# Rectification and square as separate steps, one semaphore per chunk position, and a new order of steps on every engine

## Chip, cores and metric

The kernel runs on one core of a Trainium2 chip. The metric is the device time of one execution in microseconds. Three executions of the kernel before took 266.01 to 266.58 us, median 266.3.

## What is computed

```python
# x: (8, 256, 512); ctx_2048 is v; weights of the FFN are 512 x 2048
k = layernorm(x)
# weighted running average over 256 tokens, per channel (WKV), v = ctx_2048
x = x + tanh(g_xattn) * wkv(time_decay, time_first, k, v)
h = layernorm(x)
gate = bit_linear(h, w_gate)          # 512 -> 2048
up = bit_linear(h, w_up)              # 512 -> 2048
a = up * square(relu(gate))
a = a * rsqrt(mean(a * a) + 1e-6) * subln_weight
x = x + tanh(g_ffn) * bit_linear(a, w_down)   # 2048 -> 512
# bit_linear: activations rounded to 127 steps of each row's largest magnitude,
# weights rounded to -1, 0, 1 times their mean magnitude
```

## The kernel before

The eight batches go through the kernel one after another, each as two slices of 128 tokens (s = 0, 1). The five engines have their instructions written out by hand, one function per step and engine, and one list of calls per engine; nothing plans the order at run time. Engines meet at semaphores. A list has a part written out for the first batch, where the weights are also made ternary, a loop over n = 1 to 5 that works on batches n - 1 to n + 3 at once, and a part written out for batches 5 to 7.

The WKV part of a batch: `ln1_stats` (VectorE) and `rstd1` (GpSimd) give mean and scale, `exp_k` (ScalarE) the exponentials, `turn_exp` (TensorE) transposes them, `times_v`, `scan` and `numer_denom` (VectorE) run the recurrence along the tokens, `invert_denom` (ScalarE) takes the reciprocal as logarithm and exponential, `divide` (GpSimd) multiplies, `turn_y` transposes back, and `residual` adds to x. All of these run two to three batches ahead of the FFN.

The FFN part: `ln2_center`, `ln2_square`, `rstd2`, `ln2_max`, `ln2_scale_max`, `ln2_scale_recip`, `ln2_scale_set` and `ln2_quant` normalise and round a slice; `turn_xq` (L378, the transposes at L392) and `evict_xq` (L608) bring it to the layout of the products. `gate_up` (L395) computes one chunk of 512 of the 2048 columns: four products for gate (L405), four for up (L413). The chunks are numbered g = 8 n + 4 s + j. The three PSUM banks `ps_gu` go round: gate takes bank 2g mod 3 and up bank 2g + 1 mod 3. So a gate product waits for `act_done` of chunk g - 2, whose up bank it takes, and an up product for `relu_done` of chunk g - 1, whose gate bank it takes. `relu_square` (L635) reads the gate bank into `relu_sq[:, j % 2]` (L640), waits for that, and squares in place (L642). `act_chunk` on VectorE (L877) multiplies the up bank by the square (L887). `act_g_chunk` on GpSimd (L1266) multiplies by the weight `subln` (L1278); `sum_squares` (ScalarE, L644), `rstd3`, `abs_max`, `q_max`, `q_recip`, `q_set` find the scale, and `quant` (L1302) rounds a slice. `turn_q` (L417, at L431) transposes half of it at a time into `ps_q`, `evict_q` (L615) copies it out, `down` (L434, at L445) does 16 products into `ps_out`, and `final` adds to the output.

`ps_xq`, where `turn_xq` writes, is the first part of `ps_q`. So `turn_q` waits for `evict_xq` (L426), and `turn_xq` for `evict_q` (L384, L388).

The weights come as twelve parts of 1 MB, four for each of gate, up and down. For each part some engine sums magnitudes (`weight_abs`); when four sums of a matrix are done, `weight_total` (TensorE) and `weight_scale` (VectorE) give its scale; then each part is rounded (`weight_round`) and clipped (`weight_ternary`), on ScalarE, VectorE or GpSimd as the lists say. `gate_up_scale` (L998) combines the scales of gate and up in two tiny steps (L1001, L1003). SyncE's queue (L313 to L333) issues all loads in order; `load_v_again(b)` waits for `y_done` of batch b - 2, `load_x_again(b)` for the residual of batch b - 3, and the last two parts of down for the gate parts whose space they take.

The last slice of all has steps of its own (`last_act_g`, `sum_last_squares`, `quant_last`, `down_last`), which cut its chain into smaller pieces.

## Time and profile before

| | |
|---|---|
| median of three executions | 266.3 us |
| the profiled execution's own time | 266.34 us |
| its span in the profile | 264.5 us |
| TensorE busy (products) | 211.7 us, 80% |
| VectorE busy | 230.3 us, 87% |
| ScalarE busy | 234.4 us, 89% |
| GpSimd busy | 208.1 us, 79% |
| granted clock of TensorE | 0.994 of full on average |
| chain that ended last | TensorE 51%, GpSimd 17%, VectorE 10%, issue 8%, DMA 6%, ScalarE 5% |

The profile is one execution. Its times count from the start of the span. A row of the time line gives start, length, engine, line of the kernel, operation, output and inputs with their shapes, how many instructions are merged, and in brackets the idle time of the engine before it with what ended that. The length of an instruction is longer than the distance to the next one's start, as neighbours overlap; distances are read from start to start.

### The profile page before, as it was taken

The page shows a single profiled execution, that of the slowest core. Times are in us where ns is not written, and L with a number is a line of the kernel's source. Part 1 is how long each engine was busy: PE and PEld are TensorE (multiplying, and loading weights), DVE is VectorE, ACT ScalarE, POOL GpSimd, SP SyncE. Part 2 cuts the span into 40 slices and gives each one's busy share as a digit, 9 for nine tenths or more (in the row PEclk, how much of TensorE's full clock was granted, in tenths as well). Part 3 has the DMA queues.
Part 4 walks back from the last instruction along what each step waited for, and adds up shares of the span by engine and source line. Part 5 has one row for each costly group of instructions (what it writes and reads, how often), then busy time and mean ns, then how long its engine had stood idle before and what let it go on. Part 6 is the DMA issues. An engine that isn't in the chain of part 4 may idle for free.

```text
span 264.5 us, 4102 instructions
## 1 busy us (share of the span) xinstructions
PE 211.7 (80%) x1238; PEld 110.9 (42%) x1238; DVE 230.3 (87%) x378; ACT 234.4 (89%) x375; POOL 208.1 (79%) x282
## 2 busy tenths in 40 slices
...
GB/s 226 393 387 387 392 353 381 112 161 1 0 0 0 121 41 79 9 114 45 76 18 102 70 53 40 83 40 0 40 2 41 0 4 1 79 2 0 0 79 82
DMA packets 15638, 26.54 MB, mean 100 GB/s; under 512 B 897, under 2 KB 5377, under 8 KB 15489
## 3 DMA queue, kind: packets, MB, share of 16 engines
...
q8 instruction: 10, 0.16, 0.3%
...
q14 instruction: 12, 0.09, 0.1%
...
## 4 chain that ended last, share of the span: by engine, by line
PE 51%; POOL 17%; DVE 10%; issue 8%; DMA 6%; ACT 5%; SPq 1%; DVEq 0%; POOLq 0%; ACTq 0%
PE ps_out L445 16%; PE ps_gu L405 13%; PE ps_gu L413 13%; DMA stage_a<-w_gate_t 6%; POOL stage_b L1278 4%; PE ps_turn_q L431 3%; DVE stage_b L887 2%; POOL wu L1323 2%; POOL ratio L1260 2%; DVE out_sb L965 2%; PE ps_y L375 2%; POOL stage_b L1315 1%; POOL wg L1323 1%; DVE ps_wkv L819 1%; DVE am L854 1%
## 5 line engine op out<-in xcount | busy, mean ns | idle before, releaser
L1278 POOL TENSOR_TENSOR stage_b<-stage_b,subln_b 128x512 f32<-128x512 f32 x63 | 79.6, 1276 | 0.7 <-issue 0.2
L405 PE MATMUL ps_gu<-wg,xq_t 128*128 128x512 bf16 x256 | 67.9, 389 | 9.6 <-DVE stage_b L887 5.6
L413 PE MATMUL ps_gu<-wu,xq_t 128*128 128x512 bf16 x256 | 67.4, 387 | 3.4 <-POOL wu L1323 3.4
L445 PE MATMUL ps_out<-wd,stage_q 128*128 128x512 f16 x240 | 54.6, 379 | 1.2 <-ACT stage_q L622 0.7
L887 DVE TENSOR_TENSOR stage_b<-ps_gu,relu_sq 128x512 f32<-128x512 f32 x64 | 43.5, 683 | 8.5 <-ACT relu_sq L642 7.7
L642 ACT ACTIVATE relu_sq<-relu_sq 128x512 f32<-128x512 f32 x64 | 40.4, 631 | 2.0
L640 ACT ACTIVATE relu_sq<-ps_gu 128x512 f32<-128x512 f32 x64 | 37.5, 585 | 3.6 <-PE ps_gu L405 3.6
L413 PEld LDWEIGHTS ps_gu<-wu,xq_t 128*128 128x128 bf16 x256 | 25.3, 99 | 35.1 <-POOL wu L1323 4.0
L405 PEld LDWEIGHTS ps_gu<-wg,xq_t 128*128 128x128 bf16 x256 | 23.5, 100 | 35.1 <-issue 7.1
L828 DVE TENSOR_TENSOR_SCAN hist<-decay_row,ps_wkv 128x1024 f32<-128x1024 f32 x16 | 36.5, 2280 | 0.2
L892 DVE TENSOR_REDUCE am<-stage_b 128x1 f32<-128x2048 f32 x15 | 34.2, 2279 | 2.4 <-POOL stage_b L1278 2.3
L622 ACT ACTIVATE stage_q<-ps_turn_q 128x1024 f16<-128x1024 f16 x31 | 31.3, 1009 | 4.3 <-PE ps_turn_q L431 4.2
L445 PEld LDWEIGHTS ps_out<-wd,stage_q 128*128 128x128 f16 x240 | 22.9, 98 | 28.1 <-ACT stage_q L622 1.7
L1309 POOL TENSOR_SCALAR stage_q<-stage_b,s 128x2048 f16<-128x2048 f32 x15 | 29.6, 1976 | 2.7 <-DVE s L956 1.8
L1260 POOL TENSOR_TENSOR ratio<-ratio 128x1024 f32<-128x1024 f32 x8 | 18.9, 2364 | 12.3 <-ACT ratio L632 12.3
L646 ACT ACTIVATE trash<-stage_b 128x2048 bf16<-128x2048 f32 x15 | 28.5, 1898 | 0.0
L366 PE MATMUL ps_wkv<-ident,e_tok 128*128 128x128 f32 x64 | 11.6, 312 | 14.1 <-ACT e_tok L585 9.4
L839 DVE SCALAR_TENSOR_TENSOR ratio<-ps_wkv,bonus,hist 128x512 f32<-128x512 f32 x32 | 22.4, 743 | 0.1
L431 PEld LDWEIGHTS ps_turn_q<-ident,stage_q 128*128 128x128 f16 x248 | 16.3, 98 | 7.6 <-issue 0.6
L431 PE MATMUL ps_turn_q<-ident,stage_q 128*128 128x128 f16 x248 | 18.9, 219 | 0.0
L628 ACT ACTIVATE ratio<-ratio,d_scale 128x256 f32<-128x256 f32 x32 | 14.5, 496 | 1.3 <-DVE ratio L839 1.1
L848 DVE SCALAR_TENSOR_TENSOR x<-ps_y,tanh_g,x_in 128x512 f32<-128x512 f32 x16 | 12.0, 749 | 3.4 <-PE ps_y L375 2.9
...
## 6 DMA issues: line engine op xcount, KB each, us to landing
...
```

The lines of the kernel that those rows point to most:

```text
L405: last = pe.matmul(gate_bank(g)[:, :], xq_t[:, b.parity, k, s * P:(s + 1) * P], wg[:, k, j * CH:(j + 1) * CH], start=(k == 0), stop=(k == ...
L413: last = pe.matmul(up_bank(g)[:, :], xq_t[:, b.parity, k, s * P:(s + 1) * P], wu[:, k, j * CH:(j + 1) * CH], start=(k == 0), stop=(k == KT ...
L431: last = pe.transpose(ps_q[:, i, :], q16[:, s, m * P:(m + 1) * P], ident16[:, :])
L445: last = pe.matmul(ps_out[:, :], q_t[:, s, m, :], wd[:, m, :], start=(m == 0), stop=(m == IT - 1))
L622: sc.activation(q_t[:, s, h * IT // 2:(h + 1) * IT // 2, :], ps_q[:, :, :], ACT.Copy, bias=-ROUND16)\
L640: sc.activation(relu_sq[:, j % 2, :], gate_bank(g)[:, :], ACT.Relu).then_inc(relu_done, 1)
L642: sc.activation(relu_sq[:, j % 2, :], relu_sq[:, j % 2, :], ACT.Square).then_inc(square_done, 1)
L828: ve.tensor_tensor_scan(hist[:, half, 1:], decay_row[:, half, :, :, :].rearrange("p i k t -> p (i k t)"), ps_wkv[:, :, :].rearrange("p i c ...
L887: ve.tensor_tensor(act[:, s, j * CH:(j + 1) * CH], up_bank(g)[:, :], relu_sq[:, j % 2, :], ALU.mult).then_inc(act_done, 1)
L892: ve.tensor_reduce(am3[:, s:s + 1], act_g[:, s, :], AX_X, ALU.max, apply_absolute_value=True)\
L1278: pool.tensor_tensor(act_g[:, s, c], act[:, s, c], subln_b[:, c], ALU.mult).then_inc(act_g_done, 1)
L1309: pool.tensor_scalar(q16[:, s, :], act_g[:, s, :], s2[:, s:s + 1], ROUND16, ALU.mult, ALU.add)\
```

## The change

`relu_square` on ScalarE becomes `relu` and `square`, two functions that the list calls apart. `square_done` becomes four semaphores, one for each position j of a chunk in its slice, so that squares need not come in the order of chunks; `act_chunk` waits for that of its own j. GpSimd gets a `square` too, and takes the one of batch 6, slice 1, chunk 0. `sum_last_squares` waits also for the sum of batch 7, slice 0. In the loop `ln2_center` of slice 0 goes from GpSimd to ScalarE and that of slice 1 the other way. The lists of all engines, SyncE's loads and stores among them, are in a new order, and the passes over the weights are dealt out anew among ScalarE, VectorE and GpSimd: VectorE rounds parts (0,1), (2,3) and (2,0) instead of five, ScalarE rounds four parts instead of three and takes seven sums as before, GpSimd rounds five instead of four. What each step computes stays.

The diff, cut to its core (indented less than in the file):

```diff
 gate_ready = sem("gate_ready")
 up_ready = sem("up_ready")
 relu_done = sem("relu_done")
-square_done = sem("square_done")
+square_done = [sem(f"square_done{j}") for j in range(NCH)]
 act_done = sem("act_done")
 act_g_done = sem("act_g_done")
...
 load_x(Batch(0))
 load_v(Batch(0))
 load_x(Batch(1))
+load_w(0, 2)
+load_w(0, 1)
 load_w(0, 0)
 load_w(0, 3)
-load_w(0, 1)
-load_w(0, 2)
+load_w(1, 3)
+load_v(Batch(1))
+load_w(1, 2)
+load_x(Batch(2))
 load_w(1, 1)
-load_w(1, 3)
-load_w(1, 2)
 load_w(1, 0)
-load_v(Batch(1))
-load_x(Batch(2))
+load_w(2, 1)
+load_w(2, 0)
+load_w(2, 3)
+load_w(2, 2)
 load_subln()
 load_x_again(Batch(3))
-load_w(2, 2)
-load_w(2, 3)
-load_w(2, 1)
+load_v_again(Batch(3))
 load_v_again(Batch(2))
-load_w(2, 0)
...
 turn_y(Batch(0), 0)
 turn_y(Batch(0), 1)
 weight_total(1)
+turn_exp(Batch(1), 1)
 turn_xq(Batch(0), 0)
-turn_exp(Batch(1), 1)
 gate_up(Batch(0), 0, 0)
 gate_up(Batch(0), 0, 1)
+weight_total(2)
+turn_y(Batch(1), 0)
+turn_xq(Batch(0), 1)
 gate_up(Batch(0), 0, 2)
-turn_y(Batch(1), 0)
-weight_total(2)
 turn_y(Batch(1), 1)
-turn_xq(Batch(0), 1)
 gate_up(Batch(0), 0, 3)
 gate_up(Batch(0), 1, 0)
 turn_exp(Batch(2), 0)
...
 turn_exp(Batch(2), 1)
 turn_xq(Batch(1), 0)
 gate_up(Batch(0), 1, 3)
+turn_q(Batch(0), 0, 0)
 gate_up(Batch(1), 0, 0)
-turn_q(Batch(0), 0, 0)
-gate_up(Batch(1), 0, 1)
-turn_q(Batch(0), 0, 1)
-down(Batch(0), 0)
-gate_up(Batch(1), 0, 2)
-gate_up(Batch(1), 0, 3)
-turn_xq(Batch(1), 1)
-turn_y(Batch(2), 0)
-turn_exp(Batch(3), 0)
-gate_up(Batch(1), 1, 0)
-turn_q(Batch(0), 1, 0)

 for n in range(1, B - 2):
-    prev, b, nxt, third, fourth = Batch(n - 1), Batch(n), Batch(n + 1), Batch(n + 2), Batch(n + 3)
+    prev, b, nxt, third = Batch(n - 1), Batch(n), Batch(n + 1), Batch(n + 2)
+    turn_q(prev, 0, 1)
+    gate_up(b, 0, 1)
+    down(prev, 0)
+    gate_up(b, 0, 2)
+    turn_exp(third, 0)
+    turn_y(nxt, 0)
+    turn_xq(b, 1)
+    gate_up(b, 0, 3)
+    gate_up(b, 1, 0)
     turn_y(nxt, 1)
+    turn_q(prev, 1, 0)
     gate_up(b, 1, 1)
     turn_q(prev, 1, 1)
     gate_up(b, 1, 2)
     down(prev, 1)
+    gate_up(b, 1, 3)
+    turn_exp(third, 1)
     turn_xq(nxt, 0)
-    turn_exp(third, 1)
-    gate_up(b, 1, 3)
+    turn_q(b, 0, 0)
     gate_up(nxt, 0, 0)
-    turn_q(b, 0, 0)
-    gate_up(nxt, 0, 1)
-    turn_q(b, 0, 1)
-    down(b, 0)
-    gate_up(nxt, 0, 2)
-    turn_xq(nxt, 1)
-    gate_up(nxt, 0, 3)
-    turn_y(third, 0)
-    if n < B - 3:
-        turn_exp(fourth, 0)
-    gate_up(nxt, 1, 0)
-    turn_q(b, 1, 0)
-
+
+turn_q(Batch(5), 0, 1)
+gate_up(Batch(6), 0, 1)
+down(Batch(5), 0)
+gate_up(Batch(6), 0, 2)
+turn_xq(Batch(6), 1)
+turn_y(Batch(7), 0)
+gate_up(Batch(6), 0, 3)
+gate_up(Batch(6), 1, 0)
 gate_up(Batch(6), 1, 1)
+turn_y(Batch(7), 1)
+turn_q(Batch(5), 1, 0)
 gate_up(Batch(6), 1, 2)
 turn_q(Batch(5), 1, 1)
 gate_up(Batch(6), 1, 3)
+turn_xq(Batch(7), 0)
 down(Batch(5), 1)
-turn_xq(Batch(7), 0)
-turn_y(Batch(7), 1)
 gate_up(Batch(7), 0, 0)
 gate_up(Batch(7), 0, 1)
 turn_q(Batch(6), 0, 0)
 gate_up(Batch(7), 0, 2)
+turn_q(Batch(6), 0, 1)
 gate_up(Batch(7), 0, 3)
-turn_q(Batch(6), 0, 1)
+turn_xq(Batch(7), 1)
 down(Batch(6), 0)
-turn_xq(Batch(7), 1)
...
-def relu_square(b, s, j):
+def relu(b, s, j):
     g = NCH * (SL * b.n + s) + j
     sc.wait_ge(gate_ready, g + 1)
     if not (b.n == 0 and s == 0 and j < 2):
         sc.wait_ge(act_done, g - 1)
     sc.activation(relu_sq[:, j % 2, :], gate_bank(g)[:, :], ACT.Relu).then_inc(relu_done, 1)
-    sc.wait_ge(relu_done, g + 1)
-    sc.activation(relu_sq[:, j % 2, :], relu_sq[:, j % 2, :], ACT.Square).then_inc(square_done, 1)
+
+def square(b, s, j):
+    sc.wait_ge(relu_done, NCH * (SL * b.n + s) + j + 1)
+    sc.activation(relu_sq[:, j % 2, :], relu_sq[:, j % 2, :], ACT.Square).then_inc(square_done[j], 1)

 def sum_squares(b, s):
     sc.wait_ge(act_done, NCH * (SL * b.n + s) + NCH)
...
 def sum_last_squares(i):
     c = last_parts[i]
     sc.wait_ge(act_done, NCH * SL * B - 2 + i)
+    sc.wait_ge(sumsq_done, SL * B - 1)
     sc.activation(trash[:, c], act[:, 1, c], ACT.Square, accum_out=sumsq_part[:, i:i + 1])\
         .then_inc(last_square_step, 1)
...
-weight_round(0, 0)
 ln2_square(Batch(0), 0)
-weight_abs(1, 0)
-weight_ternary(0, 0)
+weight_ternary(0, 1)
+invert_denom(Batch(1), 0)
+ln2_center(Batch(0), 1)
+weight_round(1, 0)
+ln2_quant(Batch(0), 0)
+exp_k(Batch(2))
+evict_xq(Batch(0), 0)
 ln2_square(Batch(0), 1)
-weight_round(0, 1)
-ln2_quant(Batch(0), 0)
-weight_ternary(0, 1)
-evict_xq(Batch(0), 0)
-invert_denom(Batch(1), 0)
-weight_ternary(1, 2)
-relu_square(Batch(0), 0, 0)
-relu_square(Batch(0), 0, 1)
+weight_round(1, 1)
 invert_denom(Batch(1), 1)
+relu(Batch(0), 0, 0)
+relu(Batch(0), 0, 1)
 weight_abs(2, 1)
-relu_square(Batch(0), 0, 2)
-weight_abs(2, 0)
+square(Batch(0), 0, 1)
+square(Batch(0), 0, 0)
 ln2_quant(Batch(0), 1)
-exp_k(Batch(2))
-ln2_center(Batch(1), 0)
+weight_round(2, 1)
 evict_xq(Batch(0), 1)
-relu_square(Batch(0), 0, 3)
+relu(Batch(0), 0, 2)
+ln2_square(Batch(1), 0)
...
 for n in range(1, B - 2):
     prev, b, nxt, third = Batch(n - 1), Batch(n), Batch(n + 1), Batch(n + 2)
-    relu_square(b, 0, 0)
     evict_q(prev, 0, 0)
+    relu(b, 0, 0)
     sum_squares(prev, 1)
+    square(b, 0, 0)
     evict_q(prev, 0, 1)
-    relu_square(b, 0, 1)
     invert_denom(nxt, 1)
+    relu(b, 0, 1)
+    exp_k(third)
+    square(b, 0, 1)
     ln2_quant(b, 1)
-    relu_square(b, 0, 2)
-    exp_k(third)
+    relu(b, 0, 2)
+    square(b, 0, 2)
     evict_xq(b, 1)
-    relu_square(b, 0, 3)
-    relu_square(b, 1, 0)
+    relu(b, 0, 3)
+    ln2_center(nxt, 0)
+    square(b, 0, 3)
+    relu(b, 1, 0)
     ln2_square(nxt, 0)
+    square(b, 1, 0)
     evict_q(prev, 1, 0)
-    relu_square(b, 1, 1)
+    relu(b, 1, 1)
     sum_squares(b, 0)
     evict_q(prev, 1, 1)
+    relu(b, 1, 2)
+    square(b, 1, 1)
     invert_denom(third, 0)
+    square(b, 1, 2)
     ln2_quant(nxt, 0)
-    relu_square(b, 1, 2)
+    relu(b, 1, 3)
+    square(b, 1, 3)
     evict_xq(nxt, 0)
-    ln2_center(nxt, 1)
-    relu_square(b, 1, 3)
     ln2_square(nxt, 1)

-relu_square(Batch(6), 0, 0)
 evict_q(Batch(5), 0, 0)
+relu(Batch(6), 0, 0)
 sum_squares(Batch(5), 1)
 evict_q(Batch(5), 0, 1)
+square(Batch(6), 0, 0)
 invert_denom(Batch(7), 1)
-relu_square(Batch(6), 0, 1)
 ln2_quant(Batch(6), 1)
-relu_square(Batch(6), 0, 2)
+relu(Batch(6), 0, 1)
+relu(Batch(6), 0, 2)
+square(Batch(6), 0, 1)
+square(Batch(6), 0, 2)
 evict_xq(Batch(6), 1)
-relu_square(Batch(6), 0, 3)
-relu_square(Batch(6), 1, 0)
+ln2_center(Batch(7), 0)
+relu(Batch(6), 0, 3)
+square(Batch(6), 0, 3)
...
 sum_squares(Batch(6), 1)
-relu_square(Batch(7), 0, 0)
-relu_square(Batch(7), 0, 1)
+relu(Batch(7), 0, 0)
+ln2_center(Batch(7), 1)
+square(Batch(7), 0, 0)
 ln2_square(Batch(7), 1)
+relu(Batch(7), 0, 1)
+square(Batch(7), 0, 1)
 evict_q(Batch(6), 0, 0)
-relu_square(Batch(7), 0, 2)
-relu_square(Batch(7), 0, 3)
+relu(Batch(7), 0, 2)
+ln2_quant(Batch(7), 1)
 evict_q(Batch(6), 0, 1)
-ln2_quant(Batch(7), 1)
+square(Batch(7), 0, 2)
+relu(Batch(7), 0, 3)
+square(Batch(7), 0, 3)
 evict_xq(Batch(7), 1)
 sum_squares(Batch(7), 0)
-relu_square(Batch(7), 1, 0)
-relu_square(Batch(7), 1, 1)
+relu(Batch(7), 1, 0)
+square(Batch(7), 1, 0)
+relu(Batch(7), 1, 1)
+square(Batch(7), 1, 1)
 evict_q(Batch(6), 1, 0)
-relu_square(Batch(7), 1, 2)
+relu(Batch(7), 1, 2)
+square(Batch(7), 1, 2)
 evict_q(Batch(6), 1, 1)
-relu_square(Batch(7), 1, 3)
+relu(Batch(7), 1, 3)
+square(Batch(7), 1, 3)
 sum_last_squares(0)
-evict_q(Batch(7), 0, 0)
 sum_last_squares(1)
 sum_last_squares(2)
+evict_q(Batch(7), 0, 0)
 evict_q(Batch(7), 0, 1)
...
 def act_chunk(b, s, j):

     g = NCH * (SL * b.n + s) + j
-    ve.wait_ge(square_done, g + 1)
+    ve.wait_ge(square_done[j], SL * b.n + s + 1)
     ve.wait_ge(up_ready, g + 1)
...
 numer_denom(Batch(0), 1)
-weight_abs(0, 1)
 weight_scale(0)
 weight_abs(1, 3)
+times_v(Batch(1), 0)
+scan(Batch(1), 0)
+ln1_stats(Batch(2))
 residual(Batch(0), 0)
-weight_abs(1, 2)
+weight_round(0, 1)
 ln2_max(Batch(0), 0)
+numer_denom(Batch(1), 0)
+weight_abs(1, 0)
 residual(Batch(0), 1)
-times_v(Batch(1), 0)
+weight_scale(1)
+gate_up_scale()
 ln2_scale_max(Batch(0), 0)
+times_v(Batch(1), 1)
 ln2_scale_recip(Batch(0), 0)
+ln2_scale_set(Batch(0), 0)
+scan(Batch(1), 1)
+numer_denom(Batch(1), 1)
 ln2_max(Batch(0), 1)
-weight_scale(1)
-scan(Batch(1), 0)
-ln2_scale_set(Batch(0), 0)
-numer_denom(Batch(1), 0)
-ln1_stats(Batch(2))
...
 for n in range(1, B - 2):
     prev, b, nxt, third, fourth = Batch(n - 1), Batch(n), Batch(n + 1), Batch(n + 2), Batch(n + 3)
-    act_chunk(b, 0, 1)
     abs_max(prev, 1)
     q_max(prev, 1)
     q_recip(prev, 1)
+    final(prev, 0)
     q_set(prev, 1)
+    act_chunk(b, 0, 1)
+    times_v(third, 0)
+    residual(nxt, 0)
     act_chunk(b, 0, 2)
-    final(prev, 0)
-    residual(nxt, 0)
-    times_v(third, 0)
+    scan(third, 0)
     act_chunk(b, 0, 3)
+    numer_denom(third, 0)
+    act_chunk(b, 1, 0)
     ln2_max(nxt, 0)
-    act_chunk(b, 1, 0)
-    scan(third, 0)
-    ln2_scale_max(nxt, 0)
-    ln2_scale_recip(nxt, 0)
-    numer_denom(third, 0)
-    act_chunk(b, 1, 1)
-    ln2_scale_set(nxt, 0)
-    abs_max(b, 0)
-    q_max(b, 0)
-    final(prev, 1)
-    q_recip(b, 0)
-    residual(nxt, 1)
-    q_set(b, 0)
-    act_chunk(b, 1, 2)
-    times_v(third, 1)
-    ln2_max(nxt, 1)
     if n < B - 3:
         ln1_stats(fourth)
+    abs_max(b, 0)
+    act_chunk(b, 1, 1)
+    q_max(b, 0)
+    ln2_scale_max(nxt, 0)
+    q_recip(b, 0)
+    ln2_scale_recip(nxt, 0)
+    q_set(b, 0)
+    ln2_scale_set(nxt, 0)
+    final(prev, 1)
+    act_chunk(b, 1, 2)
+    residual(nxt, 1)
+    times_v(third, 1)
     act_chunk(b, 1, 3)
+    ln2_max(nxt, 1)
     scan(third, 1)
     ln2_scale_max(nxt, 1)
+    numer_denom(third, 1)
     ln2_scale_recip(nxt, 1)
-    numer_denom(third, 1)
     ln2_scale_set(nxt, 1)
     act_chunk(nxt, 0, 0)
...
+final(Batch(6), 0)
+act_chunk(Batch(7), 1, 3)
 last_abs_max(0)
-act_chunk(Batch(7), 1, 3)
+last_abs_max(1)
+add_last_squares()
+final(Batch(6), 1)
 last_act_g()
-final(Batch(6), 1)
-add_last_squares()
-last_abs_max(1)
 last_abs_max(2)
 last_max_of_parts()
 q_max(Batch(7), 1)
...
+def square(b, s, j):
+    pool.wait_ge(relu_done, NCH * (SL * b.n + s) + j + 1)
+    pool.tensor_tensor(relu_sq[:, j % 2, :], relu_sq[:, j % 2, :], relu_sq[:, j % 2, :], ALU.mult)\
+        .then_inc(square_done[j], 1)
+
 def rstd3(b, s):
...
```

## Rows read from the trace of the kernel before

**Rows 1.** Busy time per stretch; stretches start at `down` products: length, then each engine

```profile
76.72:104.06 27.34, 25.54 (x155) 13.16 (x153) 26.39 (x41) 26.19 (x44) 25.30 (x35) 1.00 0.18 58
104.06:130.09 26.03, 25.15 (x156) 13.25 (x153) 24.87 (x43) 25.25 (x44) 23.38 (x33) 1.00 0.18 62
...
182.15:207.24 25.09, 24.97 (x156) 13.22 (x154) 23.88 (x41) 24.31 (x44) 22.23 (x30) 1.00 0.06 22
207.24:264.50 57.26, 51.97 (x327) 27.74 (x324) 36.63 (x66) 42.38 (x68) 41.26 (x56) 1.00 0.08 29
```

**Rows 2.** Time line of TensorE through one batch of the repeated part

```profile
130.09 3.62 PE L445 MATMUL ps_out<-wd,stage_q 128*128 128x512 f16 x16
133.54 1.03 PE L405 MATMUL ps_gu<-wg,xq_t 128*128 128x512 bf16 x4
...
135.27 0.39 PE L392 MATMUL ps_turn_q<-ident,z 128*128 128x128 f16 x4
135.49 1.03 PE L405 MATMUL ps_gu<-wg,xq_t 128*128 128x512 bf16 x4
...
139.82 0.61 PE L431 MATMUL ps_turn_q<-ident,stage_q 128*128 128x128 f16 x8
140.26 0.61 PE L375 MATMUL ps_y<-ident,ratio 128*128 128x128 f32 x4
140.71 1.03 PE L405 MATMUL ps_gu<-wg,xq_t 128*128 128x512 bf16 x4
...
153.93 1.04 PE L405 MATMUL ps_gu<-wg,xq_t 128*128 128x512 bf16 x4 [0.77 <-DVE stage_b L887]
```

**Rows 3.** Time line of ScalarE (ACT) in the same batch

```profile
132.37 0.89 ACT L628 ACTIVATE ratio<-ratio,d_scale 128x256 f32<-128x256 f32 x2
...
135.77 1.50 ACT L585 ACTIVATE e_tok<-x_in,nb,r 128x512 f32<-128x512 f32 x2
...
139.16 0.60 ACT L640 ACTIVATE relu_sq<-ps_gu 128x512 f32<-128x512 f32 x1 [0.26 <-PE ps_gu L405]
139.78 0.63 ACT L642 ACTIVATE relu_sq<-relu_sq 128x512 f32<-128x512 f32 x1
140.32 0.61 ACT L599 ACTIVATE trash<-z 128x512 bf16<-128x512 f32 x1
...
143.00 1.89 ACT L646 ACTIVATE trash<-stage_b 128x2048 bf16<-128x2048 f32 x1
```

**Rows 4.** Time line of all engines while the weights come in

```profile
11.01 1.91 ACT L657 ACTIVATE wg<-stage_a 128x2048 bf16<-128x2048 f32 x1 [1.72 <-DMA stage_a<-w_gate_t]
...
30.01 1.91 ACT L657 ACTIVATE wu<-stage_b 128x2048 bf16<-128x2048 f32 x1 [0.92 <-DMA stage_b<-w_up_t]
...
33.44 0.16 DVE L982 RECIPROCAL w_inv<-w_mean 128x1 f32<-128x1 f32 x1
...
38.47 1.97 POOL L1315 TENSOR_SCALAR stage_b<-stage_b,w_inv 128x2048 f32<-128x2048 f32 x1
...
38.68 1.76 DVE L1001 TENSOR_TENSOR c_gu<-w_mean 128x1 f32<-128x1 f32 x1
```

**Rows 5.** Time line of TensorE ahead of the repeated part

```profile
68.72 0.40 PE L392 MATMUL ps_turn_q<-ident,z 128*128 128x128 f16 x4 [2.19 <-ACT z L605]
...
74.03 0.62 PE L431 MATMUL ps_turn_q<-ident,stage_q 128*128 128x128 f16 x8
```

**Rows 6.** Time line of TensorE in the end

```profile
209.46 1.90 PE L445 MATMUL ps_out<-wd,stage_q 128*128 128x512 f16 x8 [0.34 <-ACT stage_q L622]
...
238.90 0.39 PE L392 MATMUL ps_turn_q<-ident,z 128*128 128x128 f16 x4
239.98 1.04 PE L405 MATMUL ps_gu<-wg,xq_t 128*128 128x512 bf16 x4 [0.69 <-ACT xq_t L612]
...
252.76 3.63 PE L445 MATMUL ps_out<-wd,stage_q 128*128 128x512 f16 x16 [0.46 <-DVE out_sb L965]
```

**Rows 7.** Page, costliest groups: GpSimd's multiplication of one chunk

```profile
L1278 POOL TENSOR_TENSOR stage_b<-stage_b,subln_b 128x512 f32<-128x512 f32 x63 | 79.6, 1276 | 0.7 <-issue 0.2
```

209 lines of the change are left out of this document (108 added, 101 removed).

## The prediction

> **What bounds the kernel now.** I first cut the span at the starts of the `down` products and read each engine's busy time per stretch [rows 1]. Between two `down(b, 0)` of the repeated part lie 26.03 us; in them TensorE is busy 25.15, ScalarE 25.25, VectorE 24.87 and GpSimd 23.38 us. No engine is idle for long: a gain needs a better fit of all four, and an order that costs one of them half a microsecond per batch costs the kernel as much, five times over. The first stretch is longer (27.34), the last one of the repeated part shorter (25.09), and the end takes 57.26.
>
> Next I read TensorE's own line through one batch [rows 2]. From start to start a `down` lasts 3.45 (130.09 to 133.54), a `gate_up` 1.73 (133.54 to 135.27), a `turn_xq` 0.22, a `turn_y` 0.45 and a `turn_q` 0.44. Eight `gate_up`, two `down`, four `turn_q`, four float32 turns and two `turn_xq` are 13.84 + 6.90 + 1.76 + 1.80 + 0.44 = 24.7 us. So TensorE stands still for 1.3 us per batch; the largest piece is 0.77 in front of the gate product at 153.93, whose bank VectorE's `act_chunk` had not read.
>
> Then ScalarE's line [rows 3]. The rectification at 139.16 is followed by its square at 139.78, 0.62 later, while the square is followed by an unrelated step 0.54 later although it is the longer instruction (0.63 against 0.60). The 0.54 is its length less 0.09 of overlap; a rectification with an unrelated step behind it would take 0.60 less 0.09, about 0.51. The dependence costs 0.11.
>
> Last I read the weights' part [rows 4, 5] and the end [rows 6], in time order, for what ends each wait.
>
> **The change part by part.**
>
> *Splitting rectification and square.* In the repeated part six of the eight pairs get another step between them: 6 x 0.11 = 0.66 us less on ScalarE per batch; its queue, 26.0 now with some 0.5 of waits in it, needs 24.7. The same split puts long steps ahead of a square: 1.89 us of `sum_squares` (1.89 long, the reading of the sum overlapping its neighbours) ahead of `square(b,0,0)`, and the 1.41 us of `exp_k` (1.50 long as a pair) ahead of `square(b,0,1)` [rows 3]. `act_chunk` waits for that square, and the gate product two chunks later waits for `act_chunk`. The semaphore per position j adds no instruction. The two `ln2_center` of a batch trade engines, 0.7 us each way, at nothing.
>
> *The repeated order on TensorE.* It now runs `turn_xq(nxt,0)`, `turn_q(b,0,0)`, `gate_up(nxt,0,0)`. `turn_q` writes the bank that holds the transposed xq and so waits for `evict_xq`. Before, one float32 turn and two products lay between, and nothing waited. The price is in the tail, where the next product waits for the same eviction: `turn_xq` starts at 238.90, the product at 239.98 [rows 6], so 1.08 from start to start less 0.22 of work, a hole of 0.85 per batch. Against it stands the 0.77 hole and most of the other 0.5, if the order hides them.
>
> I walked the new order once round, with the moment of `turn_q(prev,0,0)` as zero. TensorE: `gate_up(b,0,0)` 0.44, `turn_q` 2.17, `gate_up(b,0,1)` 2.6, `down` 4.34, `gate_up(b,0,2)` 7.8, two turns, `turn_xq` 10.4, `gate_up(b,0,3)` 10.6. ScalarE: `evict_q` 0.6 to 1.5, rectification 2.06, `sum_squares` 3.95, square 4.5, `evict_q` 5.4, one `invert_denom` of four 0.4 us steps 7.0, rectification 7.5, `exp_k` 8.9, square 9.45. So `act_chunk(b,0,1)` runs at 9.6 and frees its bank at 10.3, 0.3 ahead of `gate_up(b,0,3)`. VectorE waits 0.7 there and has that slack. The rest of the round stays clear by 0.2 to 1.0 us: `quant(b,0)` ends 1.0 before `turn_q(b,0,0)`, `evict_xq(nxt,0)` can start as soon as its transposes are done. The round is 24.7 + 0.85 + about 0.15 of small waits = **25.7 us** against 26.03. The unknown has two ends: nothing but the 24.7 of work (a hole is fully hidden), and 26.8 (the hole comes on top of the 26.03 now). I take 25.7, as it is near the hole of [rows 6] and the slacks are positive. From `down(1,0)` at 104.06 to `down(5,0)` at 207.24 are 103.2 now; four rounds are 102.8: **-0.4**. The gain is small because the short round of 25.09 has no `ln1_stats` and gains nothing from being bound by TensorE.
>
> *The first stretch.* `scan`, `numer_denom` and the last weight passes on VectorE now stand ahead of `down(0,0)` rather than behind it, so the 27.34 becomes 25.7 and 0.3 of late steps (`divide(2)` is fed 0.4 later than in a round): 26.0, **-1.3**. Ends: 25.7 and 27.34.
>
> *The weights.* Here every queue changes, SyncE's too. The first weight part landed at 11.0 and the eighth at 30.0 [rows 4]: 2.7 us for each, all of 1 MB. Now `load_v(1)` and `load_x(2)` go ahead of the last two parts of `up`, so its last part lands near 32.7, and VectorE, not ScalarE, takes its absolute sum, from 32.9 to 35.2. The scale of `up`, set at 33.44 before [rows 4], comes at 36.6: 3.0 late. What gains: the scale of `gate` comes earlier, because all four sums run on ScalarE as the parts land. The first `gate_up` starts later than now, near 42. Then it gets back: up weights ready at 42.5, 45.4, 47.3 and 51.8, and behind `gate_up(0,0,2)` near 52 stalls such as the 2.19 us for `ln2_quant` at 68.72 [rows 5] are mostly closed, since `residual`, `quant` and the passes on `down`'s weights stand earlier. `turn_q(0,0,0)` waits for `quant(0,0)`, which my walk ends at 71.2, against 74.03 [rows 5]. Ends for the entry: 71.2, and 77.0 (below).
>
> One instruction needs a price of its own. `gate_up_scale` moves ahead of `ln2_scale_max(0,0)` and of `times_v(1,1)`. Its first step, one element per partition, took 1.76 us at 38.68, and ended as GpSimd's rounding of 38.47 ended (40.44) [rows 4]; its neighbour of the same size took 0.16. In the new order both wait for the same scale and start together, so I take 1.76 rather than 0.16: about 1.0 of it reaches VectorE's later steps, and `turn_q(0,0,0)` comes at 72.2, `down(0,0)` at 76.6 against 76.72: **-0.1**. The Trainium skill, "SBUF — State Buffer", section "Who interferes with whom", has it that a VectorE instruction with two inputs in SBUF contends with a GpSimd instruction that reads SBUF, one blocking the other until it has ended. By that rule the step always pays when GpSimd's rounding started first, which speaks against moving it forward; by a price of 0.16 the sum would be 1.0 lower. The trace agrees with the rule (1.76 against 0.16).
>
> `load_v_again(3)` now stands ahead of `load_v_again(2)` in SyncE's queue and waits for `divide(1)`. That ends near 50, both parts land by 56, and `times_v(2,0)` is due at 61: nothing, unless `divide(1)` ends after 55.
>
> *The end.* `turn_xq(7,1)` now runs ahead of `down(6,0)`, which covers its eviction: -0.85; `turn_xq(7,0)` likewise goes ahead of `down(5,1)`, -0.4; the 0.34 before the second half of `down(5,0)` at 209.46 [rows 6] goes too. Against this: `gate_up(6,0,3)` waits 0.5 for `square(6,0,1)`, which now stands behind two rectifications; one square moves to GpSimd, 1.28 there by its multiplication of the same shape [rows 7] against 0.63 on ScalarE [rows 3], hidden behind `gate_up(6,1,1)`; `evict_q(7,0,0)` moves behind the last two sums of squares, and its `turn_q` waits 0.6 where it now waits on nothing, though the wait for `final(6,1)` (0.46, [rows 6]) lies in the same place. `last_act_g` moves behind `final(6,1)`, +0.6 on a chain with 1 us to spare. The walk gives 56.1 from `down(5,0)` to the end against 57.26: **-1.1**. Ends: +0.7 (if nothing is covered) and -1.8.
>
> **Sum:** -0.1 - 1.3 - 0.4 - 1.1 = -2.9. The profiled execution took 266.34 with a span of 264.5, so 263.4; the median is 266.3, the same to 0.04.
>
> **The rivals.**
>
> *The round does not improve.* ScalarE's squares come later than in my walk, the 0.3 of slack at `gate_up(b,0,3)` is gone and the round is 26.0 to 26.2. For: every queue is over 95% full. Against: the 0.66 that ScalarE gains. Price: 4 x 0.4 = +1.6, so 265.0. Chance 0.17.
>
> *The port costs nothing here.* If `c_gu` and GpSimd's rounding do not meet, or it is VectorE's step that comes first, `down(0,0)` comes at 75.6: 262.4. By the skill's rule above the one that starts first keeps the port. Chance 0.15.
>
> *Slower: the late scale of `up` goes through.* Place: the weights' part. The 3.0 us by which the scale comes late are not recovered behind `gate_up(0,0,2)` and stay in the entry to the repeated part: `turn_q(0,0,0)` at 74.03 + 3.0 = 77.0 in place of 72.2, so 263.4 + 4.8 = 268.2. For: ScalarE and VectorE are over 90% busy there and so are they later [rows 1], so lost time is hard to regain. Against: the walk has `quant(0,0)` waiting for VectorE, not for weights. It decides from an entry after 75.1. Chance 0.18, with smaller losses of the same kind.
>
> *The split does nothing.* If a rectification with another step behind it still takes 0.62, ScalarE's round is 25.4 and still under 25.7; the time stays within 0.5 of the forecast.
>
> **How the numbers follow.** My forecast with its own spread (262 to 265) has 0.44, the others as said, and 0.06 remain for no change. No change means within 0.2%, 0.5 us, about what a measurement of this kernel can tell. Faster: 0.44 + 0.15 + 0.17, less 0.01 for the edge = 0.75; slower 0.19. The range goes from 260.4 (best ends of the end and of the port together) to 267.2, which takes in part of the slower case.
>
> **What the profile would show.** Right: `down` to `down` 25.7 us in the repeated part with a hole near 0.85 ahead of `turn_q` (line 431 of the kernel before), released by the eviction of xq, and the hole ahead of the gate product gone; `down(0,0)` near 76.6, `down(1,0)` near 102.6; 56 us behind `down(5,0)`; no 0.7 hole behind `turn_xq(7,1)`; a c_gu step of over 1 us. Wrong: rounds of 26 or more with TensorE waiting for VectorE's `act_chunk` released by a square; or an entry to the repeated part after 75.

## The result, and the profile after

The changed kernel takes **262.24 us** (median of six runs, 261.74 to 262.50) where the kernel before took 266.23 beside it: ratio **0.9843**, 95% interval 0.9824 to 0.9862. The profiled execution took 262.24 with a span of 260.4, 4.1 less than before.

One thing is needed to read the times below. The kernel before has two groups of runs: of its 74 runs in this study 15 lie at 263.98 to 265.22, the others at 265.67 to 267.40. The six runs of the changed kernel lie in one group, below both.

Busy time per stretch of the changed kernel, cut at the starts of the `down` products (columns as in [rows 1]):

```profile
75.51:101.48 25.97, 25.11 (x152) 13.45 (x153) 25.24 (x43) 24.92 (x44) 23.75 (x36) 1.00 0.20 62
101.48:127.13 25.65, 24.87 (x153) 13.50 (x152) 24.73 (x43) 24.96 (x44) 23.34 (x34) 1.00 0.18 63
...
178.43:204.07 25.64, 24.86 (x153) 13.49 (x152) 23.42 (x39) 24.96 (x44) 22.03 (x30) 1.00 0.06 21
204.07:260.40 56.33, 52.05 (x325) 27.64 (x323) 36.24 (x66) 41.36 (x68) 40.24 (x52) 1.00 0.08 29
```

| piece | before | forecast | after |
|---|---|---|---|
| start to `down(0,0)` | 76.72 | 76.6 | 75.51 |
| first stretch | 27.34 | 26.0 | 25.97 |
| four rounds | 103.18 | 102.8 | 102.59 |
| end | 57.26 | 56.1 | 56.33 |

All rounds are now alike. The last one, 25.09 before because it has no `ln1_stats`, is 25.64: it lost 0.55, and the three others gained 0.38 each.

The chain of waits through a round of the changed kernel (start, length, piece) shows why they are alike:

```profile
121.35 0.44 PE ps_wkv L366 x4
121.79 0.24 PE ps_turn_q L392 x4
...
122.05 0.61 ACT xq_t L610
...
122.79 0.61 PE ps_turn_q L431 x8
...
127.29 3.45 PE ps_out L445 x16
```

The rest of the round, up to the next eviction at 147.69, is TensorE pieces end to end: no `act_chunk` and no square is on this chain. TensorE sets the round, and its one large pause is the eviction behind `turn_xq(nxt,0)`. On its time line, which answers to [rows 2]:

```profile
121.62 0.39 PE L392 MATMUL ps_turn_q<-ident,z 128*128 128x128 f16 x4
122.79 0.61 PE L431 MATMUL ps_turn_q<-ident,stage_q 128*128 128x128 f16 x8 [0.78 <-ACT xq_t L610]
...
127.13 3.62 PE L445 MATMUL ps_out<-wd,stage_q 128*128 128x512 f16 x16
```

ScalarE in the same round, as [rows 3]; L638 is now the rectification, L642 the square:

```profile
129.74 0.59 ACT L638 ACTIVATE relu_sq<-ps_gu 128x512 f32<-128x512 f32 x1
130.22 1.52 ACT L583 ACTIVATE e_tok<-x_in,nb,r 128x512 f32<-128x512 f32 x2
131.63 0.63 ACT L642 ACTIVATE relu_sq<-relu_sq 128x512 f32<-128x512 f32 x1
...
132.76 0.59 ACT L638 ACTIVATE relu_sq<-ps_gu 128x512 f32<-128x512 f32 x1
133.38 0.63 ACT L642 ACTIVATE relu_sq<-relu_sq 128x512 f32<-128x512 f32 x1
```

A rectification with another step behind it takes 0.48 from start to start, one with its own square behind it 0.62.

The weights' part, VectorE and GpSimd, as [rows 4]; L1037 is the first step of `gate_up_scale`, L1354 GpSimd's rounding:

```profile
36.46 0.16 DVE L1037 TENSOR_TENSOR c_gu<-w_mean 128x1 f32<-128x1 f32 x1
36.53 3.92 POOL L1354 TENSOR_SCALAR stage_b<-stage_b,w_inv 128x2048 f32<-128x2048 f32 x2 [0.39 <-DVE w_inv L1018]
36.66 0.21 DVE L1039 TENSOR_SCALAR c_gu<-c_gu,w_mean 128x1 f32<-128x1 f32 x1
```

The step that took 1.76 [rows 4] takes 0.16; it starts 0.07 ahead of the rounding. TensorE ahead of the loop, as [rows 5]:

```profile
63.04 1.04 PE L405 MATMUL ps_gu<-wg,xq_t 128*128 128x512 bf16 x4 [2.04 <-DVE stage_b L923]
...
67.27 1.04 PE L405 MATMUL ps_gu<-wg,xq_t 128*128 128x512 bf16 x4 [1.32 <-DVE stage_b L923]
...
70.97 0.62 PE L431 MATMUL ps_turn_q<-ident,stage_q 128*128 128x128 f16 x8 [1.81 <-POOL stage_q L1348]
```

And the end, TensorE and one wait of VectorE's, as [rows 6]:

```profile
210.49 1.04 PE L405 MATMUL ps_gu<-wg,xq_t 128*128 128x512 bf16 x4 [0.29 <-DVE stage_b L923]
...
215.37 0.69 DVE L923 TENSOR_TENSOR stage_b<-ps_gu,relu_sq 128x512 f32<-128x512 f32 x1 [1.53 <-POOL relu_sq L1316]
...
232.31 0.39 PE L392 MATMUL ps_turn_q<-ident,z 128*128 128x128 f16 x4
232.54 3.62 PE L445 MATMUL ps_out<-wd,stage_q 128*128 128x512 f16 x16
235.99 1.03 PE L405 MATMUL ps_gu<-wg,xq_t 128*128 128x512 bf16 x4
...
248.75 3.63 PE L445 MATMUL ps_out<-wd,stage_q 128*128 128x512 f16 x16 [0.39 <-DVE out_sb L1001]
```

The 0.69 behind `turn_xq(7,1)` is gone: `down(6,0)` stands over the eviction.

### The profile page after: what moved, and what is told of

It is laid out like the page before. It is cut to its first block, busy times and chain, and to the rows that moved or that the text cites. A ratio compares the mean times of both kernels' runs of the same rounds, so it can differ in the third digit from the quotient of the medians.

```text
span 260.4 us, 4104 instructions
## 1 busy us (share of the span) xinstructions
PE 210.1 (81%) x1238; PEld 112.2 (43%) x1238; DVE 226.6 (87%) x376; ACT 234.3 (90%) x378; POOL 209.3 (80%) x281
## 4 chain that ended last, share of the span: by engine, by line
PE 64%; POOL 17%; DMA 5%; issue 4%; SPq 3%; DVE 3%; ACT 2%; POOLq 0%; DVEq 0%
PE ps_out L445 18%; PE ps_gu L405 18%; PE ps_gu L413 17%; PE ps_turn_q L431 5%; DMA v_in<-ctx_v 5%; POOL stage_b L1312 4%; POOL wu L1362 3%; SPq L288 3%; PE ps_y L375 2%; POOL ratio L1294 2%; PE ps_wkv L366 2%; POOL stage_b L1354 2%; POOL wg L1362 1%; ACT xq_t L610 1%; PE ps_turn_q L392 1%
## 5 line engine op out<-in xcount | busy, mean ns | idle before, releaser
L638 ACT ACTIVATE relu_sq<-ps_gu 128x512 f32<-128x512 f32 x64 | 37.8, 593 | 3.7 <-PE ps_gu L405 3.6
L642 ACT ACTIVATE relu_sq<-relu_sq 128x512 f32<-128x512 f32 x63 | 39.3, 628 | 0.6
L366 PEld LDWEIGHTS ps_wkv<-ident,e_tok 128*128 128x128 f32 x64 | 9.1, 163 | 17.9 <-issue 9.6
L1001 DVE SCALAR_TENSOR_TENSOR out_sb<-ps_out,osc,x 128x512 f32<-128x512 f32 x15 | 11.2, 750 | 4.3 <-PE ps_out L445 3.4
```

Of the source, the lines that this page charges most:

```text
L638: sc.activation(relu_sq[:, j % 2, :], gate_bank(g)[:, :], ACT.Relu).then_inc(relu_done, 1)
L642: sc.activation(relu_sq[:, j % 2, :], relu_sq[:, j % 2, :], ACT.Square).then_inc(square_done[j], 1)
```

## The experiments

Lines of the diffs are calls in the lists. The kernel before, run beside each set of experiments, has medians of 266.09 to 266.42, so differences of times of some 0.3 us between experiments say nothing.

### Where the time sits: the old lists ahead of the loop

The changed kernel with all lists ahead of the loop as before (loads, weights, first batch); the loop and the end are the new ones.

> Edit: changed kernel with the lists of the kernel before on every engine up to the repeated part (loads, weights and first batch), repeated part and end as changed. Theory: down(0,0) comes back to about 76.7 us and, as scan and numer_denom of batch 2 stand behind the last weight pass again, the first stretch costs up to 1 us more: 263.5 to 264.8 in all. Rival (the new start gives nothing, the end takes all back): 262.2, within 0.5.

Measured: median 266.01 of 12 runs, ratio 0.9972 (0.9943 to 1.0000), more than either expectation allowed, and two groups like the kernel before: five runs at 264.00 to 264.77, seven at 265.99 to 266.87. The profiled run is a low one: four rounds 102.59 and the end 56.36 as in the changed kernel, but `down(0,0)` at 76.05 and a first stretch of 27.10. So even this low run is 1.7 behind at `down(1,0)`, and the two groups belong to the lists ahead of the loop. Part of the 1.7 is the edit's own. Where the old lists meet the new loop, the two `turn_q` of a slice have no chunk between them, and the second waits for the eviction, which it does in neither kernel:

```profile
73.88 0.61 PE L431 MATMUL ps_turn_q<-ident,stage_q 128*128 128x128 f16 x8 [1.21 <-ACT stage_q L620]
```

This run therefore does not say to the tenth what the new lists ahead of the loop are worth.

### gate_up_scale and GpSimd's passes

One call later in the changed kernel:

```diff
-gate_up_scale()
 ln2_scale_max(Batch(0), 0)
+gate_up_scale()
```

> Edit: in the changed kernel gate_up_scale goes one step of VectorE later, behind ln2_scale_max(0,0). The first tiny step of it then starts about 0.2 us behind GpSimd's rounding of a weight part instead of 0.07 us ahead of it. Theory (a VectorE step with both inputs in SBUF stands until the GpSimd instruction that started before it has ended): the step takes 1.7 to 1.9 us instead of 0.16, down(0,0) comes at 76 to 76.6 instead of 75.51, and the time is 0.5 to 1.0 us up. Rival (the order does not matter): 0.16 us again and 262.2.

Measured 262.19 (261.89 to 262.57): the condition of the expectation was not met. The step started at 36.35, the rounding at 36.41, and it took 0.15. It tells nothing of a collision, so the step was put clearly inside the rounding:

```diff
-gate_up_scale()
 ln2_scale_max(Batch(0), 0)
 times_v(Batch(1), 1)
+gate_up_scale()
```

> The changed kernel, with gate_up_scale behind times_v(1,1) on VectorE, so that its first step would start near 37.5, inside GpSimd's rounding of 36.5 to 38.5. Theory (the step that comes second waits for the port): the c_gu step takes 0.8 to 1.8 us, or times_v does if it meets the rounding first; down(0,0) comes up to 1.0 later than 75.5 and the time is 262.5 to 263.2. Rival (the port costs nothing there, or the loss is made good before down(0,0)): c_gu 0.16 to 0.3, time 262.0 to 262.4.

Measured 262.76 (262.45 to 262.92), +0.5, with the step at 1.06, as the theory had it. Then the other way round, in the kernel before, first one place earlier:

```diff
 numer_denom(Batch(1), 0)
+gate_up_scale()
 ln1_stats(Batch(2))
 ln2_scale_max(Batch(0), 1)
-gate_up_scale()
```

> The kernel before, with gate_up_scale called ahead of the statistics of batch 2, so that its first step starts near 37.2, 1.2 us ahead of GpSimd's rounding at 38.47. Theory (in the kernel before this step meets the rounding in most runs, and waits 1.6 us for it; the runs at 264.6 are those in which it came first): the step takes 0.16 to 0.2, all runs lie at 264.3 to 264.9, none at 266.4. Rival (the two groups of runs have another cause, and the 1.76 us of the step are hidden): most runs stay at 266.0 to 266.6.

Measured 265.76 (264.51 to 267.23) beside 266.09, ratio 1.000 (0.9973 to 1.0027): neither outcome, and the step took 1.34. Then to the place that the changed kernel gives it:

```diff
 weight_scale(1)
+gate_up_scale()
 scan(Batch(1), 0)
...
-gate_up_scale()
```

> The kernel before, with gate_up_scale called right behind weight_scale(1), as the changed kernel does it, so that its first step starts with w_mean just written and about 0.1 ahead of GpSimd's next instruction. Theory (the 1.6 us that the step loses in the profile of before, and the 1.2 us that it lost one call earlier, are lost to a GpSimd instruction under way, and that is what parts the runs at 264.5 from those at 266.3): the step takes 0.16 to 0.2, all runs lie between 264.0 and 265.0. Rival (the two groups of runs have another cause): the runs spread over 264.2 to 267 as before, median 265.5 or more.

Measured 264.91 beside 266.30, ratio **0.9962** (0.9936 to 0.9987); nine runs at 264.43 to 265.17, three at 266.52 to 267.14. That is near the theory, but not all runs are low. The step and what GpSimd had under way, in the time lines: first the changed kernel with the step behind `times_v(1,1)`,

```profile
35.96 3.92 POOL L1354 TENSOR_SCALAR stage_b<-stage_b,w_inv 128x2048 f32<-128x2048 f32 x2 [0.26 <-DVE w_inv L1018]
36.88 1.06 DVE L1037 TENSOR_TENSOR c_gu<-w_mean 128x1 f32<-128x1 f32 x1
```

then the kernel before with the step one place earlier (L1323 clips a rounded part),

```profile
36.82 1.89 POOL L1323 TENSOR_SCALAR wu<-stage_b 128x2048 bf16<-128x2048 int16 x1
37.39 1.34 DVE L1001 TENSOR_TENSOR c_gu<-w_mean 128x1 f32<-128x1 f32 x1
```

then with the step right behind the scale,

```profile
33.68 0.16 DVE L1001 TENSOR_TENSOR c_gu<-w_mean 128x1 f32<-128x1 f32 x1
33.76 1.97 POOL L1315 TENSOR_SCALAR stage_b<-stage_b,w_inv 128x2048 f32<-128x2048 f32 x1
```

and last the low run with the old lists:

```profile
36.56 1.90 POOL L1362 TENSOR_SCALAR wu<-stage_b 128x2048 bf16<-128x2048 int16 x1
38.13 0.34 DVE L1035 TENSOR_TENSOR c_gu<-w_mean 128x1 f32<-128x1 f32 x1
38.45 1.97 POOL L1354 TENSOR_SCALAR stage_b<-stage_b,w_inv 128x2048 f32<-128x2048 f32 x1
```

Each time the step ends as GpSimd's pass ends: 37.94 (half of the merged pair), 38.73, 38.47, and 40.44 in [rows 4]. It waits for whatever pass is under way, rounding or clipping, and costs 0.16 where it starts first. Moving it one place earlier only changed the pass it met, which the expectation had overlooked. In the low run with the old lists it met only the last 0.34 of a pass.

With the step behind the scale, `down(0,0)` of the kernel before comes at 75.28 instead of 76.72, and its first stretch (27.30), rounds (103.16) and end (57.26) stay. The way from the one to the other can be followed. The scale is set at 33.48 against 33.44; VectorE's rounding of `up` starts at 42.24 against 43.66, GpSimd's clipping behind it at 43.58 against 45.00, and TensorE waits for that, first in [rows 4]'s profile, then with the step moved:

```profile
47.92 1.89 PE L413 MATMUL ps_gu<-wu,xq_t 128*128 128x512 bf16 x4 [3.41 <-POOL wu L1323]
...
46.50 1.04 PE L413 MATMUL ps_gu<-wu,xq_t 128*128 128x512 bf16 x4 [1.47 <-POOL wu L1323]
```

The 1.42 stays up to `down(0,0)`. The first of these products took 1.89 and the second 1.04, as the granted clock was 0.79 from 45 to 53 in the one profile and 1.00 in the other. That adds nothing here: the next step, `turn_y(1,0)`, waits for `divide` in both, and starts at 52.37 against 50.94.

The same rows say what may part the two groups. In the low run with the old lists the scale was set at 32.89, 0.55 earlier than in [rows 4], while GpSimd's first rounding with it started no earlier (33.69 against 33.71). So VectorE met only the end of a pass. From there on that run is 1.97 ahead (the product above at 45.95, `turn_q(0,0,0)` at 72.06 against 74.03), which is 0.55 and 1.42, what the collision cost above, and about the distance of the groups. This is one profile of each group, so it is likely and not shown.

An obvious rival is TensorE's clock. It does not part the groups: with a mean granted clock of 0.993 or 0.994 the kernel before has six runs at 263.98 to 264.73 and seven at 266.04 to 266.67. But it can add to a run. The three high runs with the step behind the scale have the three lowest means (0.974, 0.974 and 0.981, the others 0.986 to 1.000), and the profile with the step one place earlier, also 0.974 and the longest of its twelve, shows how (the last columns are granted clock, DMA share and GB/s):

```profile
71.00:78.00 7.00, 6.25 (x24) 2.77 (x24) 6.97 (x13) 5.58 (x7) 6.21 (x10) 0.59 0.00 0
```

There the four products of a gate take 1.89 (1.04 in [rows 6]), `turn_xq` at 68.56 is 0.16 ahead of [rows 5] and `down(0,0)`, at 78.69, is 2.0 behind; 1.1 of that comes back in its first stretch (26.26). Of the three high runs no profile was kept, so for them the clock is a guess.

Inside the changed kernel the collision costs less. `down(0,0)` came at 75.71 instead of 75.51, but in that run the scale was set at 35.70, 0.56 earlier. From the scale to `down(0,0)` are 40.01 against 39.25, and 39.1 to 39.5 in seven of the eight profiles of changed lists that have the step ahead of the pass (the eighth, `ln2_square` moved alone, has 40.0, at a granted clock of 0.52 from 50 to 55 where the changed kernel has 0.66). So of the 0.90 more that the step took, some 0.5 to 0.9 reached `down(0,0)`, which fits the +0.5 of the median.

### The split by itself, and the new order without it

The loop of the changed kernel with every square right behind its rectification again; the semaphores and all other lists stay:

```diff
 relu(b, 0, 0)
+square(b, 0, 0)
 sum_squares(prev, 1)
-square(b, 0, 0)
```

and likewise for the other five that stood apart.

> Edit: in the repeated part of the changed kernel each square stands right behind its rectification again, all else in place. Theory (TensorE bounds the round, the split itself gives little): ScalarE needs 6 x 0.11 = 0.66 us more per round, 25.35 of 25.65, so the distance from down to down stays under 25.9 and the time within 1 us of 262.2. Rival (the split is what made the round shorter): the distance grows by the whole 0.66 us, to 26.3, and the time by 3.3 us to 265.5.

Measured 263.51 (263.15 to 264.39), ratio 0.9912; rounds of **26.00**, 0.35 more: between the two expectations, half of the 0.66. (The profiled run is the longest of the six, 264.39, so the rounds of the others may be a little shorter.) TensorE's `turn_exp(third,0)` waits 0.3 at 133.61 for `exp_k`, which now stands behind a pair and in a longer queue; the chain of waits runs through ScalarE from the sum of squares to there.

The kernel before with the split alone; in four of eight pairs one short step between:

```diff
 relu(b, 0, 0)
 evict_q(prev, 0, 0)
+square(b, 0, 0)
...
 relu(b, 1, 0)
 ln2_square(nxt, 0)
+square(b, 1, 0)
```

and the same with `evict_xq` for (1,2) and `ln2_square` for (1,3).

> The kernel before with nothing changed but this: rectification and square are called apart, with one short step between them in four of the eight pairs of a round. Theory (the split by itself gives ScalarE 4 x 0.11 us per round and little of it reaches TensorE, since it stands still for the round's own waits): the round falls by 0.0 to 0.3 from 26.0, the time by 0 to 1.5. Rival (the split is what gained): the time falls by 2 us or more, to 264.2 or under, with rounds near 25.6.

Measured **269.26** (269.07 to 270.03), ratio 1.0131 (1.0095 to 1.0168): slower, outside both. Three rounds take 26.53. ScalarE, VectorE, then TensorE, of this kernel:

```profile
128.30 1.02 ACT L622 ACTIVATE stage_q<-ps_turn_q 128x1024 f16<-128x1024 f16 x1 [0.39 <-PE ps_turn_q L431]
129.22 0.62 ACT L644 ACTIVATE relu_sq<-relu_sq 128x512 f32<-128x512 f32 x1
...
142.27 0.69 DVE L921 TENSOR_TENSOR stage_b<-ps_gu,relu_sq 128x512 f32<-128x512 f32 x1 [0.59 <-ACT relu_sq L644]
...
152.45 1.02 PE L405 MATMUL ps_gu<-wg,xq_t 128*128 128x512 bf16 x4 [0.53 <-DVE stage_b L921]
...
155.55 1.04 PE L405 MATMUL ps_gu<-wg,xq_t 128*128 128x512 bf16 x4 [0.77 <-DVE stage_b L921]
```

The square at 129.22 (L644) was ready, and stands behind an eviction that itself waited 0.39 for TensorE. The square of chunk (1,0) stands behind `ln2_square`, which could not start before GpSimd's `ln2_center` had ended, and VectorE's `act_chunk` waits 0.59 for it at 142.27. The step between brings its own wait to the square. The chain of waits of this kernel runs through both squares and VectorE to the gate product at 152.45. Its 0.53 is new, and about what the round grew by; the 0.77 at 155.55 stood in [rows 2] too. So in the new order the six opened pairs are worth 0.35 per round, and in the old order four opened pairs cost 0.5, as steps that wait stand between them.

### The round: three ways to shorten the pause

Turns swapped, so that `turn_exp` covers part of the eviction:

```diff
-turn_exp(third, 1)
 turn_xq(nxt, 0)
+turn_exp(third, 1)
 turn_q(b, 0, 0)
```

> Edit: in the repeated part of the changed kernel turn_xq(nxt,0) goes ahead of turn_exp(third,1). Theory (TensorE's own queue and the hole behind turn_xq bound the round): the float32 turn of 0.44 us covers half of the 0.85 us hole, so the distance from down to down falls from 25.65 to about 25.2 us, and over five rounds the time falls by 2.0 to 2.2 us, to about 260.1. Rival (ScalarE or VectorE bounds the round): the distance stays at 25.65 and the time within 0.5 us of 262.2.

Measured **261.71** (261.46 to 261.83), ratio 0.9843 (0.9813 to 0.9872), the lowest of all. The pause falls from 0.78 to 0.39, but the round only to 25.58: the time is within 0.5 of 262.2, as the rival had it. The chain of waits of this kernel:

```profile
121.13 0.46 PE ps_wkv L366 x4
...
122.22 0.68 DVE stage_b L923
...
127.05 1.23 POOL stage_b L1312
...
129.51 2.32 POOL ratio L1294
...
132.15 0.66 PE ps_y L375 x4
```

and from there TensorE to the next `turn_exp` at 146.71. A loop over `turn_exp`, VectorE's `act_chunk`, scan and scale of slice 1, GpSimd's multiplication, `divide` and `turn_y` binds at 25.58; the swap itself moved `turn_exp` back and so fed it.

Next, on top of it, `ln2_square` of slice 1 out of the way of `evict_q`:

```diff
 evict_q(prev, 0, 0)
 relu(b, 0, 0)
+ln2_square(b, 1)
 sum_squares(prev, 1)
...
 evict_xq(nxt, 0)
-ln2_square(nxt, 1)
```

> The changed kernel with turn_xq(nxt,0) ahead of turn_exp(third,1) (as in the run with the turns swapped, round 25.58, time 261.7), and ln2_square of slice 1 taken from the end of ScalarE's round to behind relu(b,0,0) of the next one, so that evict_q(b,0,0) no longer stands behind a wait for GpSimd's ln2_center. Theory (after the swap the round is set by the loop down -> final -> residual -> ln2_center -> ln2_square -> evict_q): the round falls to 25.2 to 25.4, the time to 260.5 to 261.3. Rival (ScalarE's and VectorE's own work sets 25.6): the round stays at 25.5 to 25.65, the time at 261.4 to 262.

Measured 267.30 (266.72 to 267.97), rounds of 26.71, far above both expectations. VectorE, and GpSimd one round on:

```profile
131.51 2.29 DVE L930 TENSOR_REDUCE am<-stage_b 128x1 f32<-128x2048 f32 x1 [1.27 <-POOL stage_b L1314]
...
153.60 0.19 POOL L1262 TENSOR_SCALAR ve<-ssq 128x1 f32<-128x1 f32 x1 [1.49 <-ACT trash L597]
```

`rstd2`, which needs the late sum, stands in GpSimd's queue ahead of the multiplications of chunks (1,2) and (1,3), which `abs_max` waits for. So it was moved too:

```diff
 act_g_chunk(b, 1, 1)
-rstd2(nxt, 1)
 act_g_chunk(b, 1, 2)
+rstd2(nxt, 1)
```

> The run with ln2_square one place into the next round (26.71 per round, 267.3), with one more call moved: rstd2 of slice 1, for which GpSimd waited 1.49 us there, goes behind act_g of chunk (1,2). Theory (that loss was the multiplications queued behind rstd2 on GpSimd, and the loop of waits that is left at 25.58 is the one over ln2_square): rounds of 25.2 to 25.45, time 260.3 to 261.4. Rival (moving ln2_square late delays the scale of slice 1 whatever GpSimd does, or the engines' own work sets 25.6): rounds of 25.6 or more, time 261.8 or more.

Measured 263.05 (262.84 to 263.19), rounds of 25.82, as the rival had it. The place of `rstd2` in GpSimd's queue was the cause of the 0.9 between the two, but the theory of the remaining loop falls: `evict_q` still waits for TensorE's `turn_q`, not for `ln2_square`, and `sum_squares`, 0.6 later behind `ln2_square`, delays `divide` and with it `turn_y`.

The third way puts the turn ahead of a whole chunk:

```diff
 down(prev, 1)
-gate_up(b, 1, 3)
 turn_exp(third, 1)
 turn_xq(nxt, 0)
+gate_up(b, 1, 3)
```

with `evict_xq(nxt,0)` ahead of `relu(b,1,3)` on ScalarE.

> The changed kernel with turn_exp(third,1) and turn_xq(nxt,0) ahead of gate_up(b,1,3) on TensorE, and evict_xq(nxt,0) ahead of relu(b,1,3) on ScalarE, so that 1.7 us of products cover the eviction. Theory (what is left of the hole behind turn_xq is TensorE's own wait in a round that TensorE bounds, 0.78 in the changed kernel, 0.39 with the turns swapped; no other loop binds above 25.4): the hole is gone, at most 0.2 is waited for ln2_quant in its place, rounds of 25.0 to 25.4, time 259.7 to 261.2. Rival (the other engines' loop, met at 25.58 with the turns swapped, binds whatever TensorE's order): rounds of 25.5 to 25.7 with new waits, time 261.4 to 262.4.

Measured 263.37 (263.28 to 264.67), ratio 0.9902, rounds of 25.89: above the rival's range too. The pause is gone and others stand in its place (TensorE, VectorE):

```profile
133.20 0.66 PE L375 MATMUL ps_y<-ident,ratio 128*128 128x128 f32 x4 [0.37 <-POOL ratio L1297]
...
146.54 0.40 PE L392 MATMUL ps_turn_q<-ident,z 128*128 128x128 f16 x4 [0.30 <-ACT z L603]
...
149.13 0.69 DVE L923 TENSOR_TENSOR stage_b<-ps_gu,relu_sq 128x512 f32<-128x512 f32 x1 [0.61 <-ACT relu_sq L642]
```

`relu(b,1,3)` is late, so `act_chunk(b,1,3)`, `ln2_scale_max`, GpSimd's multiplication and `divide` are late. The chains of waits of the four kernels of this section all run through `divide`. In three they come to it over VectorE or GpSimd's `rstd2`, and GpSimd's multiplication; in the one with `rstd2` moved they come from ScalarE's `sum_squares`.

### The end: down(6,0) first again

```diff
-turn_xq(Batch(7), 1)
 down(Batch(6), 0)
+turn_xq(Batch(7), 1)
```

> The changed kernel with down(6,0) ahead of turn_xq(7,1), as in the kernel before. Theory (the eviction behind turn_xq(7,1) is covered by down(6,0) alone): a hole of 0.69 or more ahead of the gate product behind turn_xq(7,1), all else in place, time +0.7 to +0.9, to 262.9 to 263.2. Rival (the end waits for something else, such as GpSimd's square or the scales of batch 7, and the hole is free): +0.0 to +0.3.

Measured 263.03 (262.86 to 263.18), +0.8, as expected. The gate product behind it:

```profile
237.04 0.81 PE L405 MATMUL ps_gu<-wg,xq_t 128*128 128x512 bf16 x3 [0.92 <-ACT xq_t L610]
```

against 235.99 without a wait. The price of an uncovered eviction was right.

## Why the prediction was right, and which step of it missed

The forecast was 263.4; of the -2.9 of its sum against -4.1 measured, 1.1 of the 1.2 missing are one term. The rounds, the first stretch and the end came out for the reasons given; the entry did not.

**The weights: missed.** The step that failed is "both wait for the same scale and start together, so I take 1.76 rather than 0.16". They don't start together: VectorE wrote the scale itself and went on 0.20 after the last step's start, GpSimd had to be told and took 0.27. VectorE came first by 0.07, and in the profiles of the eight other kernels with the step in or next to this place by 0.06 to 0.08. So the rival "the port costs nothing here", which had 0.15, took place, in its branch where VectorE's step comes first: `down(0,0)` 75.51, forecast there 75.6, time 262.4 against 262.24. The Trainium skill, "SBUF — State Buffer", section "Who interferes with whom", says that issue order decides who blocks; the rows agree (0.16 first, 1.06 and 1.34 second), and my use of it needed that order and guessed it. The share was about right: where a collision was forced, 0.5 to 0.9 of the 0.90 on VectorE reached `down(0,0)`, against 1.0 of 1.6 in the sum.

The same one call moved in the kernel before gives -1.44 at `down(0,0)` in its profile, as much as all new lists together (-1.21). So up to `down(0,0)` the new lists gain nothing beyond that call; they make good a scale that comes 2.8 late. That late scale cost nothing at the entry: set at 36.26 against 33.44, first `gate_up` at 41.73 (forecast 42), and recovered. But the stalls behind `gate_up(0,0,2)` are not "mostly closed": 2.04, 1.32 and 1.81 stand in the rows before `turn_q(0,0,0)`, in other places than the 2.19 before. The rival with the late scale did not happen, and `quant(0,0)` was, as forecast, what `turn_q` waited for.

**The first stretch: right.** -1.37 against -1.3. It is 27.30 with the old lists and `gate_up_scale` moved, and 27.10 with the old lists and the new loop, so the gain is that of the lists ahead of the loop. The cut at `down(0,0)` is not clean, though: in the profile in which `down(0,0)` came 2.0 late, the old lists have a stretch of 26.26.

**The rounds: right.** 25.65 against 25.7, the pause 0.78 against 0.85, and TensorE sets them, as the walk said. From `turn_q(prev,0,0)` the walk had `down` at 4.34 and the end of `square(b,0,1)` at 9.45; the rows have 4.34 and 9.47. The saving per opened pair was 0.14, forecast 0.11. The warning that the short round "gains nothing" was too mild: it lost 0.55. That "every queue is over 95% full" holds for three engines; GpSimd was at 90%. The prediction has no term for the split in the old order; there it costs 0.5 per round.

**The end: right.** 56.33 against 56.1. `turn_xq(7,1)` gave 0.8 (forecast 0.85). `gate_up(6,0,3)` waited 0.29 (0.5), the `down` at 248.75 0.39 for `final` (0.6 for the turn was forecast in the same place). GpSimd's square of batch 6 took 1.04 (1.28). VectorE waited 1.53 for it, but the chain of waits runs over TensorE alone from 210.49 to 232.70 and does not touch it: it was hidden from TensorE, as forecast.
